# Dummy products on TensorE between the stages of an eight-layer transformer kernel

**Profile.** One profiled execution on the slowest core, in us unless ns is written; L12 is line 12 of the kernel. 1 busy time (PEld: TensorE's weight loads), 2 busy tenths in 40 slices (PEclk: granted clock), 3 DMA queues, 4 the chain that ended last, 5 costly groups with the idle time before them and its releaser, 6 DMA issues. The chain is left out here.

```text
span 3131.9 us, 48654 instructions
## 1 busy us (share of the span) xinstructions
PE 2461.8 (79%) x12890; PEld 1071.7 (34%) x13071; DVE 2414.6 (77%) x4107; ACT 1840.4 (59%) x3671; POOL 1232.8 (39%) x1657
## 2 busy tenths in 40 slices
PE   4697699999999699969999999795755555555566
PEld 3443222222222353424444444385621111111455
DVE  5666788888888466878888888364389999999843
ACT  1212588888888410326666666313349999999442
POOL 1013533333334201639999999604550000000145
PEclk9899899999999889979999999887889999999778
DMA  4001422222233200732222222343421111110045
GB/s 97 1 1 37 118 73 73 75 79 72 73 106 92 67 1 0 243 131 85 86 86 86 86 86 75 135 145 119 137 96 35 33 32 32 34 32 28 0 129 154
DMA packets 204324, 240.32 MB, mean 77 GB/s; under 512 B 57024, under 2 KB 123328, under 8 KB 203936
## 3 DMA queue, kind: packets, MB, share of 16 engines
q1 hardware_dynamic: 164464, 209.21, 20.9%
q0 software_dynamic: 29696, 23.27, 3.1%
q10 hardware_dynamic: 9968, 5.51, 0.7%
HBM read 153.46 MB, written 83.76 MB: 76 GB/s over the span
## 5 line engine op out<-in xcount | busy, mean ns | idle before, releaser
L1261 DVE TENSOR_REDUCE neg_max<-ps 128x1 f32<-128x1024 f32 x512 | 602.4, 1219 | 96.2 <-PE ps L1155 89.4
L1234 ACT ACTIVATE prob<-ps 128x512 f32<-128x512 f32 x1024 | 556.1, 601 | 100.3 <-PE ps L1169 87.0
L1693 POOL TENSOR_TENSOR acc<-acc,prob 128x512 f32<-128x512 f32 (+3 forms) x640 | 580.1, 954 | 32.1 <-PE ps L1508 32.1
L2233 DVE TENSOR_REDUCE neg_max<-ps 128x1 f32<-128x1024 f32 x512 | 579.3, 1210 | 3.2 <-PE ps L2219 3.2
L2255 ACT ACTIVATE ps<-ps,neg_max 128x1024 f32<-128x1024 f32 x512 | 557.0, 1088 | 0.8 <-DVE neg_max L2233 0.4
L2219 PE MATMUL ps<-k_stack,q_stack 128*128 128x512 bf16 x992 | 312.3, 396 | 268.3 <-ACT ps L2255 263.6
L1662 DVE TENSOR_REDUCE neg_max<-ps 128x1 f32<-128x512 f32 (+7 forms) x512 | 388.0, 758 | 17.5
L1621 ACT ACTIVATE prob<-ps 128x512 f32<-128x512 f32 (+3 forms) x640 | 270.6, 473 | 215.4 <-PE ps L1496 158.9
L1169 PE MATMUL ps<-q_stack,k_stack 128*128 128x512 bf16 x946 | 293.8, 387 | 17.0 <-DMA q_stack<-shift_rows 9.9
L1179 PE MATMUL ps<-prob,v 128*32 128x512 f32 x2048 | 281.6, 622 | 3.7 <-ACT prob L1234 0.7
L2355 POOL TENSOR_TENSOR x_res<-x_res,w_b_bo_row 128x512 f32 x8 | 12.6, 1616 | 583.4 <-SPq L2317 583.4
(11 more groups left out here) (313 smaller groups left out, 3820.0 us busy)
## 6 DMA issues: line engine op xcount, KB each, us to landing
q_stack<-q_parts SPq DMA_DIRECT2D x576, 48.0 KB
k_stack<-k_parts SPq DMA_DIRECT2D x576, 48.0 KB
w<-in_f_w SPq DMA_DIRECT2D x80, 256.0 KB, 3.2
o_quads<-o_out SPq DMA_DIRECT2D x64, 256.0 KB, 4.6
v<-v_wide SPq DMA_DIRECT2D x32, 512.0 KB
o_pairs<-o_out SPq DMA_DIRECT2D x64, 256.0 KB, 5.9
num<-o_pairs SPq DMA_DIRECT2D x8, 2048.0 KB, 8.1
q_parts<-parts SPq DMA_DIRECT2D x24, 384.0 KB, 2.8
```

Source lines behind the costliest of these rows:

```text
L1234: nc.scalar.activation(prob[:, m % RING, :], ps[:, bank(m), :], ACT.Exp).then_inc(exped.sem, 1)
L1261: nc.vector.tensor_reduce(neg_max[:, i.slot(2), m:m + 1], ps[:, first:first + 2, :].rearrange("p b n -> p (b n)"), AX.X, ALU.max, negate=T ...
L1693: nc.gpsimd.tensor_tensor(sums, sums, weights(j, u, h), ALU.add).then_inc(added.sem, 1)
L2233: nc.vector.tensor_reduce(neg_max[:, i.slot(2), qt:qt + 1], ps[:, 2 * (qt % 4):2 * (qt % 4) + 2, :], AX.XY, ALU.max, negate=True).then_inc ...
```

**Timings so far.**

| | before |
|---|---|
| time, median of 3 | 3134.0 us (3133.84 to 3138.36) |
| profiled execution, its own time | 3133.6 us |
| its span | 3131.9 us |
| mean granted TensorE clock | 0.931 |
| TensorE (PE) busy | 2461.8 us (79%) |
| VectorE (DVE) busy | 2414.6 us (77%) |
| ScalarE (ACT) busy | 1840.4 us (59%) |
| GpSimd (POOL) busy | 1232.8 us (39%) |

**Task.**

```python
x = x + linear_attention(layernorm(x))   # 16 heads of 8, elu + 1
x = x + routed_pair_ffn(layernorm(x))    # 8 experts, top 2, capacity limit
x = x + full_attention(layernorm(x))     # 16 heads of 8, softmax
x = x + routed_pair_ffn(layernorm(x))
x = x + causal_attention(layernorm(x))   # latent keys and values, 64 wide
x = x + best_expert_ffn(layernorm(x))    # 8 experts, the best one
x = x + row_attention(layernorm(x))      # weights are summed over their row
x = x + best_expert_ffn(layernorm(x))
```

**Patch.** A helper multiplies the identity by a weight of 256 columns, in float32, into a PSUM bank whose content nobody reads afterwards. It is called in ten places of TensorE's programs: at the end of a stage (linear attention, routed layer, both score stages, both attention outputs, the output of the row attention), ahead of the first transpose (routed layer, projections, router), and inside one attention output, where it comes with one more wait each. The routed layer and the router run twice, and the projections three times. The number of products is the helper's last argument.

```diff
@@ new helper
+def keep_turning(nc, S, bank, products):
+
+    for n in range(products):
+        nc.tensor.matmul(S.ps[:, bank, 0:2 * P], S.ident[:], S.a0_wkv[:], start=True, stop=True)
@@ linear_attention, end of TensorE's program
                 batch(BATCH - 1, True)
+                keep_turning(nc, S, T, 18)
@@ routed_pair_ffn, start and end
+                keep_turning(nc, S, YB, 5)
                 transpose(0)
                 transpose(1)
...
                         if (g, k) == (HG - 1, 0):
                             count(1)
+                keep_turning(nc, S, HB[0], 20)
@@ project_qkv, start
+        keep_turning(nc, S, T, 12)
         transpose(0, 0)
         batches(pe, group)
@@ attend, end
             run(pe, step)
+            keep_turning(nc, S, S1, 11)
@@ attend_pairs, end
             run(pe, step)
+            keep_turning(nc, S, SMALL, 20)
@@ attention_output
                 fold_latent_key(pe)
+                x_ready.wait(pe, 0)
+                keep_turning(nc, S, 0, 14)
                 for g in range(FIRST, GROUPS):
                     o_ready.wait(pe, g - FIRST)
                     x_ready.wait(pe, g - FIRST)
                     product(g, num[:, g - FIRST, 0, :])
+                x_ready.wait(pe, FIRST - 1)
+                keep_turning(nc, S, FIRST - 1, 15)
@@ wide_attention_output, end
                             products(g - 1, half)
+                keep_turning(nc, S, 0, 15)
@@ weighted_values_output, end
                         op.then_inc(o_mm.sem, 1)
+                keep_turning(nc, S, 0, 38)
@@ route_best, start
                 l_mm.open(pe)
+                keep_turning(nc, S, T[0], 6)
                 with pe.Fori(0, PAIRS) as b:
```

**After the run.** The kernel now needs 0.91% more time.

The kernel became slower: 3166.0 us, the median of ten runs (3158.9 to 3173.6), against 3137.8 us for the kernel before in ten runs beside them. The ratio is 1.0091, with a 95% interval of 1.0077 to 1.0106.

What follows compares the result with a forecast made beforehand. Most of the span was taken as held by work already at a granted clock of 1.00, with gains after seams: 10 + 7 + 4.5 + 2 = 23.5 us, less 3 and 3.5, giving 3117 us from 3134.0, range 3101 to 3130.

Steps and rivals of the forecast that it cites:

- Both sides of its sum: Over all stages: gains of 10 + 7 + 4.5 + 2 = 23.5 us, against subtractions of 3 us and 3.5 us.
- the price of one product: At every added product: 256 columns cost 18.9 / 64 = 0.30 us, less when one follows another.
- The overrun: At all seams together: TensorE arrives late where a gap is shorter or the clock has fallen; 3 us subtracted.
- Its worst case: At some twelve seams: products overrun by 1 to 2 us, grant still falls inside fronts; 3146 us; slower by over 0.2%: 0.05.
- one gap of 9 us: Ahead of the projections: 20 and 12 products take about 8 us in a gap of 9.
- The gain: At fronts, routers, projections and output layers: full clock after the seams saves 23.5 us before subtractions.
- forecast 5 each: Front of each routed layer (logits, transposes, hidden products): about half goes at full clock; 5 us, twice.
- forecast 3.5 each: In each router: TensorE solid at 0.50 for 20 us, some 5 us can go; 3.5 us taken, twice.
- 17 were forecast: Routed layers and routers together: gains of 10 + 7 us.
- forecast 1.5 us shorter each: Three projections start cold, some 4 us of TensorE work each before the grant returns; 1.5 us each.
- as the prediction had feared: Inside the logits: the grant may fall again, as 8 columns did not raise it in 20 us; 3.5 us subtracted.

**Why the prediction was wrong.**

It forecast 3117 us, 17 us faster, in a range of 3101 to 3130. The kernel took 3166.0 us against 3137.8, ratio 1.0091. Both sides of its sum failed, the costs and the gains, and the costs turned the sign.

**The main cause is that the added products outlast the gaps, and TensorE arrives last at the barriers.** With the products at the ends of stages cut to what the gaps hold (18 to 10, 20 to 12, 38 to 21 and so on), and everything else left as in the changed kernel, the kernel took 3137.0 us instead of 3166.0: by the ratios to the kernel before, 1.0018 against 1.0091, that is 23 us less. VectorE's waits for TensorE at seven barriers, 33.6 us in the changed kernel, fell to 11.3 us, as before the change.

**The step that failed is the price of one product.** The prediction took the row of the profile for the key and value products of the linear attention, 18.9 us busy for 64 matmuls, and had 0.30 us for a float32 product of 256 columns, less in a row. The 64 were not products. The code of the linear attention issues 32 (four for each of eight groups), and the profile counts two matmuls for each float32 product. So that row says 0.59 us. Back to back at full clock 18 products took 7.94 us, or 0.44 us each; the 14 inside the attention output, at a mean granted clock of 0.73, took 0.61 us each, and the 12 of the third projections, at 0.64, took 0.70. The prediction held 18 products to be about 5 us in a gap of 5; they were 8, and VectorE's wait rose by 3.4 us at that seam alone. Counting the calls in the code against the count in the row would have shown it. The Trainium skill, page "FP8 and Floating Point Precision", section "TensorE Precision Notes", says that true FP32 takes four passes through the array; four times 256 columns at 2.4 GHz are 0.43 us, an estimate from that page, and the trace agrees with 0.44.

**The overrun was named, but mis-sized by a factor of more than eight.** The prediction subtracted 3 us for TensorE being late at all seams together. The trace shows 25.8 us: 3.4, 3.4, 2.1, 3.4, 2.7 and 7.2 us at six barriers by VectorE's waits (1.30 to 4.66, 1.37 to 4.81, 1.75 to 3.85, 1.82 to 5.24, 2.05 to 4.75 and 1.59 to 8.81), and 2.7 and 0.8 us at two more by ScalarE's. Its worst case, with a chance of 0.05 for anything slower, was 1 to 2 us at some twelve seams: the right mechanism and still too small, at 3146 us.

**The products inside the attention output were overlooked.** They stand in TensorE's program behind a matmul that waits for VectorE, and when that wait ends, the output matmuls are ready too. TensorE takes its matmuls in order, so 8.55 us of idle arithmetic stood on the path, and VectorE's wait went from 1.65 to 9.02 us. Without them that stage was 5.9 us shorter, and the kernel took 3158.2 us (ratio 1.0079 to the kernel before, interval 1.0056 to 1.0101).

**The products at the starts were taken as free.** The prediction put the 12 ahead of the projections into one gap of 9 us with the 20 before them, and named no cost for the others. In the third projections the clock was at half when they came; 24 matmuls filled 8.4 us (2308.71 to 2317.09) and the stage grew by 3.5 us. Without the products at all starts the third projections took 51.75 us instead of 55.93 and the first 57.54 instead of 58.71, but the second projections did not gain (81.65 against 81.43), the two routers lost 0.8 and 1.0 us, and the kernel's time of 3162.5 us, with a ratio of 1.0100 to the kernel before, can't be told from the changed one.

**The gain was right in kind, and over all stages far too large.** The front of the first routed layer did run at full clock, at 1.00 for 12 us. With the ends cut, so that no lateness hides it, the two routed layers were 2.9 and 1.2 us shorter than before (forecast 5 each) and the routers 0.6 and 1.1 us (forecast 3.5 each): 5.8 us together, where 17 were forecast. Of these, the 1.2 us were not won at the front. The first layer's first hidden product came 2.9 us earlier (8.42 us after the stage's start against 11.32), but the second's did not (11.66 against 11.31); and the rest of a routed layer differs by 1.5 us from trace to trace. The size for one layer was near: with the products at the starts left out, the first layer's first hidden product came at 7.02 us, 4.3 us earlier than before. What failed is that both layers would gain it (the second's came 1.3 us earlier, at 10.02) and that the products at the start are free: in the changed kernel, with the five of them, the first layer's came at 8.37 us, so 1.4 of the 4.3 us were gone again. The three projections were 0.9, 0.9 and 2.3 us longer with the ends cut (forecast 1.5 us shorter each). In the changed kernel the first transposes of the first projections came 5.4 us after the stage's start instead of 2.2, at a clock of 1.00, and the stage was 0.9 us longer: full clock and slack together gave back 2.3 of the 3.2 us that the products had taken. In the router, TensorE at full clock was no longer solid (3.56 and 3.31 of 4 us busy) while VectorE had 3.74 and 3.13, so it runs close to VectorE's pace there; and the grant fell back to 0.50 after 8 us, as the prediction had feared.

What stays open is why filling just the gap up to VectorE's end gave 3128.3 us, 5.0 us under the kernel before (ratio 0.9987, interval 0.9976 to 0.9999), although the clock in the first two windows of 4 us was 0.69 and 0.50 at the first routed layer's front and 0.59 and 0.50 at the second's. The difference lies in the first score stage, ahead of that stage's own added products, and the one trace of the kernel before leaves open whether it comes from the change.

**What to carry to other kernels.**

Work that fills a wait must end before the wait does: measure the gap at the engine that releases the barrier, take the filler's time from how it runs back to back, and count how many matmuls the profile shows for one call in float32. A filler in an in-order queue is put ahead of the wait that it is to fill, never behind it. And a full clock is worth only what TensorE's own path is worth: look at what the other engines have in the same windows before counting half of TensorE's time as gain.

**What was not expected of the hardware.**

In these rows the grant did not follow the busy time. In the router before the change TensorE was busy for 3.98 to 4.00 of every 4 us at 0.50, from 2096 to 2116 us. In the changed kernel it entered the router at 1.00, and the grant fell between 2120 and 2124 us, while TensorE was busy for 3.31 of 4 us with the same transposes and logits, to 0.50 in the next window, where it was busy for 4.00. The Trainium skill, page "TensorE: Matmul & The Clock Gate", section "What's actually happening", says that "the default state is throttled, and activity releases the throttle". If the profile's busy time is taken for that activity, this stretch of 20 us does not agree: it stayed at 0.50. What in the work the grant follows instead no run here shows.

The first routed layer's front differs: it held 1.00 through transposes and logits in the changed kernel for 8 us, with the hidden products behind them. With the products at the ends cut and those at the starts kept, the second routed layer's front had 0.67, 0.91 and 0.52 in its first three windows of 4 us, and its first hidden product came no earlier than before, where the first layer's, with two windows at 1.00, came 2.9 us earlier. So the same code at a second place did not keep the clock. The length of the gap ahead of a front does not tell it either: at the first routed layer TensorE was idle for 2.23 us with the 18 products ahead of the barrier and none behind it, and the grant held at 1.00; with 10 ahead and none behind it was idle for 2.33 us, and the grant fell 0.4 us after the transposes had begun.
